# Experts scatter straight into the output; 36 of 64 head blocks computed beside the attention, their rows added behind the last scatter

## The diff under test

Stages three and four receive `out` and use it in place of `acc`: the residual is stored into it and the experts scatter into it, where rows beyond the last token are dropped by a bounds check. The fifth stage's copy is gone. Beside the attention 36 blocks are computed instead of 32, spread evenly at 17 steps each over the 640 steps; the reciprocal of the sum moves from GpSimd (a power of -1) to VectorE, and three input buffers are used instead of two. Beside the experts remain 28 blocks, of which GpSimd multiplies 8 heads instead of 12 and VectorE 8 instead of 4. The adds of pairs between the scatters are gone; 16 of them, over 32 blocks, follow the last scatter.

```diff
-        minus_one = sb("p2_minus_one", [P, H])
+        weighed_at = lambda m: 18 + 17 * m
+        MAXIMA_AT = {11 if m == 0 else weighed_at(m) - 14: m for m in range(P2_BLOCKS + 1)}
+        PROBS_AT = {weighed_at(m) - (2 if m == 0 else 4): m for m in range(P2_BLOCKS)}
...
-                step(nc.gpsimd.tensor_tensor(head_inv[:, :], head_sum[:, :, 0], minus_one[:, :], ALU.pow), before + 9)
...
+            for m in range(2):
+                score_heads(m)
+            shift_heads(0)
+            for m in range(P2_BLOCKS):
+                weigh_heads(m)
+                if m + 1 < P2_BLOCKS:
+                    shift_heads(m + 1)
+                if m + 2 < P2_BLOCKS:
+                    score_heads(m + 2)
+                if m in DIVIDED_AFTER:
+                    divide(DIVIDED_AFTER[m])
...
+                if m:
+                    dve.wait_ge(head_summed, m)
+                    if m >= 2:
+                        dve.wait_ge(head_done, 2 + m - 1)
+                    nc.vector.reciprocal(head_inv[:, :], head_sum[:, :, 0]).then_inc(head_inverted, 1)
...
-                sp.dma_start(acc_v[b, c], res[:, c % 2, :, :]).then_inc(res_stored[c % 2], 16)
+                sp.dma_start(out_v[b, c], res[:, c % 2, :, :]).then_inc(res_stored[c % 2], 16)
...
-    NB = T // P - HEAD_BLOCKS
+    NB = T // P - P2_BLOCKS
+    acc = out_v.rearrange("b c p t d -> (b c t p) d")
-    HP = 12
+    HP = 8
-    PIECES = {2: (6, 6), 3: (4, 4, 4)}
+    PIECES = {2: (4, 4), 3: (3, 2, 3)}
...
             def add_tile(n):
                 pool.wait_ge(y_copied, n + 1)
                 if n:
                     pool.wait_ge(y_added, 16 * RT * n)
-                if pairs[0]:
-                    pool.wait_ge(pair_added, 16 * pairs[0])
...
-                        compute_op=ALU.add).then_inc(y_added, 16)
+                        bounds_check=T - 1, oob_is_err=False, compute_op=ALU.add).then_inc(y_added, 16)
...
             for n in range(N_TILE):
                 if n:
                     add_tile(n - 1)
-                ...
-                add_pair(ADDED[n], n)
+                if n in WEIGHED:
+                    weigh(*WEIGHED[n])
             add_tile(N_TILE - 1)
             pool.wait_ge(y_added, 16 * RT * N_TILE)
-            pool.wait_ge(pair_added, 16 * NB // 2)
+            for u in range(2):
+                pool.wait_ge(oh_stored[u], 16 * NB // 2)
+            for k in range(HEAD_BLOCKS // 2):
+                add_pair(k)
+            pool.wait_ge(pair_added, 16 * HEAD_BLOCKS // 2)
...
 def phase5_combine(nc, apart, res_v, attn_v, pos_v, gates_v, expert_rows, out_v):
-                    eng.dma_start(out_v[b, c].rearrange("p t d -> t p d"), acc[b, c]).then_inc(stored[i], 16)
+    route(*SHARED["route"], out_v)
+    experts(*SHARED["experts"], out_v)
+    SHARED["stack"].close()
```

More of the change, by code:

```diff
@@ L60 @@
 UNITS = HEAD_BLOCKS // 2
+MORE_BLOCKS = 4
+P2_BLOCKS = HEAD_BLOCKS + MORE_BLOCKS
 RW = D + 2
@@ L66, in block_of, with early_block @@
     return 4 * (m // 2) + 2 * half + m % 2
+def early_block(m):
+    return block_of(m, 0) if m < HEAD_BLOCKS else block_of(m - MORE_BLOCKS, 1)
 def wait_apart(eng, sem, value, apart):
@@ L798, in phase2_attend @@
         spread = sb("p2_spread", [P, S // 2])
-        head_in = sb("p2_head_in", [P, 2, 3, H, DH])
+        head_in = sb("p2_head_in", [P, 3, 3, H, DH])
         terms = sb("p2_terms", [P, H, H, DH])
@@ L827, in phase2_attend @@
         ones_set = sem("p2_ones_set")
-        head_loaded = [sem(f"p2_head_loaded{s}") for s in range(2)]
+        head_loaded = [sem(f"p2_head_loaded{s}") for s in range(3)]
         head_steps = sem("p2_head_steps")
@@ L832, in phase2_attend @@
         head_shifted = sem("p2_head_shifted")
+        head_summed = sem("p2_head_summed")
+        head_inverted = sem("p2_head_inverted")
         head_probs_done = sem("p2_head_probs_done")
@@ L840, in phase2_attend, with stored_at @@
         block = ctx.enter_context(nc.Block())
-        HEADS_AT = (12, 14)
         INVERSE_AT = 10
-        HEADS_STORED_AT = (12, 20)
+        weighed_at = lambda m: 18 + 17 * m
+        MAXIMA_AT = {11 if m == 0 else weighed_at(m) - 14: m for m in range(P2_BLOCKS + 1)}
+        PROBS_AT = {weighed_at(m) - (2 if m == 0 else 4): m for m in range(P2_BLOCKS)}
+        def stored_at(m):
+            n, i = divmod(weighed_at(m) + 10, N_STEP)
+            return N_STEP * n + (i // 2 if i < 26 else 20 if i < 31 or n == UNITS - 1 else N_STEP)
+        HEADS_STORED_AT = {stored_at(m): m for m in range(P2_BLOCKS)}
+        assert len(HEADS_STORED_AT) == P2_BLOCKS
+        assert max(MAXIMA_AT) < UNITS * N_STEP and max(HEADS_STORED_AT) < UNITS * N_STEP
+        DIVIDED_AFTER = {max(m for m in range(P2_BLOCKS) if weighed_at(m) < N_STEP * (n + 2) + 2): n for n in range(UNITS - 1)}
+        assert len(DIVIDED_AFTER) == UNITS - 1
         def turn_of(s, i):
@@ L893, in store_values, with load_heads, store_heads @@
                 store_quotient(sp, o, raw, n, quotient_steps)
[L895 to L901, removed]
+            def load_heads(m):
+                if m >= 3:
+                    sp.wait_ge(head_done, 2 + m - 2)
+                sp.dma_start(head_in[:, m % 3, :, :, :].rearrange("p i h d -> p (i h d)"), head_qkv[early_block(m)]
+                             ).then_inc(head_loaded[m % 3], 16)
+            def store_heads(m):
+                sp.wait_ge(head_done, 2 + m + 1)
+                sp.dma_start(attn_rows[early_block(m)], head_o[:, m % 2, :, :].rearrange("p h d -> p (h d)")
+                             ).then_inc(head_stored[m % 2], 16)
             sp.sem_inc(loaded[0], N_LOAD)
@@ L905, in _ @@
             sp.sem_inc(neg_stored, 64)
-            for u in range(2):
-                load_heads(u, u)
+            for m in range(3):
+                load_heads(m)
             set_ones(sp, k6[2], ones, ones_set)
@@ L920, in _ @@
                         load_sums(n - 1)
[L921 to L925, removed]
+                    if N_STEP * n + i in HEADS_STORED_AT:
+                        m = HEADS_STORED_AT[N_STEP * n + i]
+                        store_heads(m)
+                        if m + 3 < P2_BLOCKS:
+                            load_heads(m + 3)
                     for c in range(NC - 1):
@@ L945, in _ @@
             nc.gpsimd.memset(piece_max[:, :, :, :, :], -3e38)
[L946 to L956, removed]
+            nc.gpsimd.memset(neg_max[:, :], 0.0).then_inc(consts, 1)
@@ L958, in step, with score_heads @@
+            taken = [0]
+            def step(ins):
+                taken[0] += 1
                 ins.then_inc(head_steps, 1)
-                wait_apart(pool, head_steps, count, apart)
-            def score_heads(m, u, loads, before):
-                wait_apart(pool, head_loaded[u], 16 * loads, apart)
+                pool.wait_ge(head_steps, taken[0])
+            def score_heads(m):
+                u, slot = m % 2, m % 3
+                pool.wait_ge(head_loaded[slot], 16 * (m // 3 + 1))
@@ L964, in score_heads @@
                 step(nc.gpsimd.tensor_tensor(
[L965 to L968, removed]
+                    terms[:, :, :, :], head_in[:, slot, 0, :, :].unsqueeze(2).to_broadcast([P, H, H, DH]),
+                    head_in[:, slot, 1, :, :].unsqueeze(1).to_broadcast([P, H, H, DH]), ALU.mult))
@@ L969, in score_heads @@
+                for width in (8, 4, 2):
                     step(nc.gpsimd.tensor_tensor(terms[:, :, :, 0:width], terms[:, :, :, 0:width],
-                                                 terms[:, :, :, width:2 * width], ALU.add), before + 2 + k)
-                    width //= 2
+                                                 terms[:, :, :, width:2 * width], ALU.add))
                 nc.gpsimd.tensor_tensor(head_s[:, u, :, :], terms[:, :, :, 0], terms[:, :, :, 1], ALU.add
                                         ).then_inc(head_scored, 1)
-                wait_apart(pool, head_scored, m + 1, apart)
@@ L976, in shift_heads @@
-            def shift_heads(m, u):
-                wait_apart(pool, head_max_done, m + 1, apart)
+                pool.wait_ge(head_scored, m + 1)
+            def shift_heads(m):
+                u = m % 2
+                pool.wait_ge(head_max_done, m + 1)
                 nc.gpsimd.tensor_tensor(head_s[:, u, :, :], head_s[:, u, :, :],
@@ L980, in shift_heads, with weigh_heads @@
                                         ).then_inc(head_shifted, 1)
-            def weigh_heads(m, u, stores, before):
-                wait_apart(pool, head_probs_done, m + 1, apart)
+            def weigh_heads(m):
+                u = m % 2
+                pool.wait_ge(head_probs_done, m + 1)
+                if m:
+                    pool.wait_ge(head_inverted, m)
+                src = head_p[:, u, :, :]
+                for width in (8, 4, 2):
+                    step(nc.gpsimd.tensor_tensor(head_sum[:, :, 0:width], src[:, :, 0:width], src[:, :, width:2 * width], ALU.add))
+                    src = head_sum[:, :, :]
```

(114 more changed lines are left out.)

## The program it belongs to

```python
x  = L0_attn_x                       # (4, 2048, 256): 8192 tokens of 256
xn = layernorm(x)
x  = x + heads_attn(xn) + ffn(xn)

def heads_attn(xn):                  # for each token alone: 16 heads against 16 heads
    Q, K, V = rope(xn@Wq+bq), rope(xn@Wk+bk), xn@Wv+bv      # (b, s, 16, 16)
    score = einsum('bsid,bsjd->bsij', Q, K) / 4
    return einsum('bsij,bsjd->bsid', softmax(score), V)

def ffn(x):
    x = x + mla(rmsnorm(x))          # causal attention over 2048 tokens, 16 heads of 16
    return x + moe(rmsnorm(x))       # top 2 of 8 experts, 256 -> 512 (silu) -> 256
```

## Baseline

| what | us |
|---|---|
| median of three runs (lowest to highest) | 2885.27 (2885.18 to 2887.36) |
| profiled execution, its own time / its span | 2890.86 / 2889.0 |
| 1000 to 1500 us (attention units): PE / DVE / ACT / POOL busy | 479.29 / 457.64 / 361.62 / 429.90 |
| 2300 to 2800 us (expert tiles): PE / DVE / ACT / POOL busy | 448.69 / 457.91 / 241.85 / 389.29 |
| idle of TensorE ahead of the tiles' transposes, until their rows landed (2170 to 2889 us) | 80.9 |
| VectorE's ten operations on one block beside the experts, means added up (4.36+4.43+0.42+0.42+0.34+0.21+1.21+0.24+4.42+0.42) | 16.5 |

### One profiled run, no edit

One profiled execution on the slowest core, in us unless ns is written; L12 is line 12 of the kernel. 1 busy time (PEld: TensorE's weight loads), 2 busy tenths in 40 slices (PEclk: granted clock), 3 DMA queues, 4 the chain that ended last, 5 costly groups with the idle time before them and its releaser, 6 DMA issues. The chain is left out here.

```text
span 2889.0 us, 58374 instructions
## 1 busy us (share of the span) xinstructions
PE 2543.6 (88%) x21356; PEld 1302.9 (45%) x21356; DVE 2236.6 (77%) x3720; ACT 1606.6 (56%) x2421; POOL 2113.7 (73%) x1196
## 2 busy tenths in 40 slices
PE   7999878999999999999999999996673988988892
PEld 4544432333333333333333333224563877777782
DVE  5557858899889988998899989902563899889970
ACT  2322225677777777777777777684442544444441
POOL 4543339698889888988898889884675777778772
PEclk9999999999999999999999999997775999999996
DMA  5785552133233323332333232105865565566555
GB/s 179 228 251 196 170 183 60 49 80 93 53 85 87 93 53 85 87 93 53 84 87 93 54 85 77 44 19 161 263 213 172 116 126 124 122 127 131 126 91 145
DMA packets 235945, 334.91 MB, mean 116 GB/s; under 512 B 30024, under 2 KB 175272, under 8 KB 234920
## 3 DMA queue, kind: packets, MB, share of 16 engines
q1 hardware_dynamic: 208072, 287.54, 34.4%
q0 software_dynamic: 27360, 39.73, 8.0%
q10 hardware_dynamic: 256, 4.19, 0.4%
HBM read 246.96 MB, written 154.04 MB: 139 GB/s over the span
## 5 line engine op out<-in xcount | busy, mean ns | idle before, releaser
L1047 DVE TENSOR_REDUCE p_piece_max<-p_ring 128x1 f32<-128x512 f32 (+3 forms) x2160 | 1293.2, 654 | 136.8 <-PE p_ring L157 66.8
L1105 ACT ACTIVATE p_probs<-p_st 128x1024 f32<-128x1024 f32 (+3 forms) x1280 | 1078.8, 897 | 413.9 <-PE p_st L1168 215.7
L1168 PE MATMUL p_st<-unit_q,unit_k 64*128 64x512 bf16 (+3 forms) x3520 | 432.7, 348 | 39.5 <-ACT p_probs L1105 23.2
L1186 PE MATMUL p_pv<-p_probs,unit_vg 128*32 128x512 f32 (+3 forms) x3520 | 412.1, 543 | 0.0
L1855 POOL DMA_INDIRECT acc<-p_y,p_rows x142 | 223.3, 1573 | 142.7 <-issue 56.1
L170 PE MATMUL p_ring<-unit_k,unit_q 64*128 64x512 bf16 (+3 forms) x1600 | 271.4, 352 | 27.9 <-DVE p_piece_max L1047 25.4
L964 POOL TENSOR_TENSOR p_terms<-p_head_in 128x4096 f32<-128x4096 f32 x32 | 282.9, 8839 | 8.9 <-DMA p_head_in<-head_qkv 4.6
L985 POOL TENSOR_TENSOR p_terms<-p_head_p,p_head_in 128x4096 f32<-128x4096 f32 x32 | 283.3, 8853 | 3.6 <-ACT p_head_p L1112 3.6
L2020 PE MATMUL p_y_ps<-p_w,p_hid 128*128 128x256 f32 x1136 | 276.8, 400 | 0.0
L969 POOL TENSOR_TENSOR p_terms<-p_terms 128x2048 f32<-128x2048 f32 (+2 forms) x96 | 252.7, 2632 | 17.4 <-POOL p_terms L969 11.4
L991 POOL TENSOR_TENSOR p_terms<-p_terms 128x2048 f32<-128x2048 f32 (+2 forms) x96 | 252.6, 2631 | 17.1 <-POOL p_terms L991 11.4
(11 more groups left out here) (192 smaller groups left out, 3477.5 us busy)
## 6 DMA issues: line engine op xcount, KB each, us to landing
p_w<-ffn_w SPq DMA_DIRECT2D x142, 512.0 KB
qk_parts<-p_parts SPq DMA_DIRECT2D x64, 384.0 KB, 3.6
head_qkv<-p_heads SPq DMA_DIRECT2D x16, 1536.0 KB, 6.8
p_rows<-rows_by_expert SPq DMA_DIRECT2D x71, 258.0 KB, 3.5
unit_q<-qk_parts SPq DMA_DIRECT2D x132, 128.0 KB, 3.2
unit_k<-qk_parts SPq DMA_DIRECT2D x132, 128.0 KB, 3.6
v_padded<-p_vx SPq DMA_DIRECT2D x16, 1024.0 KB, 8.0
p_head_in<-head_qkv SPq DMA_DIRECT2D x32, 384.0 KB, 4.2
```

The lines of the kernel that those rows point to most:

```text
L1047: nc.vector.tensor_reduce(piece_max[:, n % 2, h:h + heads, i, pc], ring_ps[g % RING][:, 0:heads * width].rearrange("p (h k) -> p h k", h=h ...
L1105: nc.scalar.activation(probs[:, 2 * turn_of(s, i) + u, :, 0:width], st_ps[u][:, :, 0:width], ACT.Exp).then_inc(probs_done, 1)
L1168: last = nc.tensor.matmul(st_ps[u][:, half, 0:width], k6[s][rows, PAIR * second + u, kt * P:(kt + 1) * P], q6[s][rows, PAIR * second + u, ...
L1186: last = nc.tensor.matmul(pv_ps[hh * VW:(hh + 1) * VW, skip:CT], vg[s][:, kt, hh * VW:(hh + 1) * VW], probs[:, 2 * turn_of(s, i) + hh % PA ...
```

## Measured

Faster: a run takes 3.1% less time than it did.

The changed kernel takes 2797.27 us (2796.31 to 2798.51, four runs), the one before 2886.32 us (four runs): a ratio of 0.9691, 95% interval 0.9674 to 0.9708, or 89.0 us less. Three marks divide that: the first transpose of expert rows, the last matrix product of an expert tile (both taken at their start on TensorE), and the end of the span.

The account below looks back on a forecast made before the run. TensorE was taken to bound the attention, and three close chains the expert tiles. 2885 + 5 (attention) - 35 (tiles) - 8 (end) = 2847 us, range 2822 to 2872.

Parts of the forecast that it names:

- The step that failed: Beside the experts, 71 tiles at about 8.4 us would take 7.9 us each: minus 35 us.
- the 36.0 us of wait: Beside the experts, GpSimd's wait ahead of scatters that came from the pair adds, as read from the profile before.
- a block on VectorE at 17.7 us: Beside the experts, VectorE would have 28 blocks of about 17.7 us, 496 us instead of 528.
- Three chains: Beside the experts: VectorE's 16.5 us per block, GpSimd's scatters, products and pair adds, VectorE's 45.6 us waiting for GpSimd's products.
- TensorE's wait for rows as a shadow of the other chains: Beside the experts, TensorE's 80.9 us of waiting for rows were taken as the shadow of the three chains.
- The attention: TensorE bounds; GpSimd's about 41 us per block just fits in 40.9; 5 us allowed for waits and added reciprocals.
- the 2.9 of the power: In the attention, GpSimd's power of 2.9 us per block goes, leaving about 41 of some 43 us.
- The end: After the tiles, the 29.7 us copy and about 6 us of waits go, 16 adds take 28 us: gain 8 us.
- the 1.7 us for one add's transfer: At the end, each of the 16 adds of 256 KB was assumed to take perhaps 1.7 us to transfer.
- The way to the other side: Adds not overlapping, 66 us, GpSimd behind in the attention, tiles bound by scatters: about 2920 us; chance of slower 0.06.

## Review

### Why the prediction was right about the direction and too low in the gain

2847 us was forecast, with 2822 to 2872 as the range; 2797.3 us was measured. The direction was right. The gain was 89.0 us instead of 38. The stretch of the 71 expert tiles is taken from the first transpose of their rows to the last product.

- **The main cause: the adds of pairs between the scatters had held the expert tiles, and behind them stood VectorE's blocks.** The 71 tiles shrank from 609.7 to 537.3 us. With nothing but the adds moved behind the last scatter, the kernel before took 566.0 us for them (-43.7). The changed kernel with 12 heads on GpSimd, as before, which adds the move of four blocks to the attention and the direct output, took 530.2 (-35.8). The new split of heads then cost some 7 us again. Blocks and adds help each other: with the adds left between the scatters, the four blocks alone brought 21.0 us (588.7), and even that with two adds fewer in the loop.
- **The step that failed: the tiles would come down from 8.4 to 7.9 us each, 35 us.** They came down by 72.4 us. The forecast named the adds, but had only the 36.0 us of wait that the profile puts down to them as their price, and a rate of 8.4 us to start from. The stretch of 71 tiles was 609.7 us, 8.6 us per tile, so the start was 0.2 us too low, 13 us in all. And 7.6 us per tile were reached, not 7.9, another 24 us. The forecast put a block on VectorE at 17.7 us, from means added up to 16.5 us before and 1.2 us for four more heads. Measured were 17.2 us: before, the same ten operations, whose records overlap a little, followed each other in 16.1 us where nothing held them, and the product with 8 heads took 2.28 us and not twice 1.21. From the second block on VectorE ran nearly without waits, busy 395.33 of 400 us. 28 blocks at 17.2 us, spread over 64 tiles, are 7.5 us per tile.
- **Three chains were called close together, without saying which one was the limit.** In the kernel before it was GpSimd's. One tile's scatter followed the last after 7.1 us (the median with a product of 6 heads in between), and after 12.6 us (the mean of 16) where an add stood there. ScalarE had a tile's result ready 7.0 us before its scatter started (median over tiles 5 to 65), in the changed kernel 1.0 us: GpSimd was the late one, and no longer is. The 36.0 us show only part of what the adds cost. They are the waits ahead of 10 of the 16 scatters that follow an add, and the other 6 are put down to ScalarE; yet all 16 scatters started 0.8 us after their add had landed, and ScalarE's result had been ready for 5.7 us or more. The idle time ahead of all 16 is 56.2 us, and ahead of the adds themselves, mostly until the scatter had landed, another 17.7 us.

GpSimd in the kernel before, from one tile's scatter across an add to the next (12.83 us; the bracket of the last line names ScalarE, but the add had landed at 2468.4 us and the result been ready since 2461.4):

```profile
2456.39 1.58 POOL L1855 DMA_INDIRECT acc<-p_y,p_rows  x1 [0.17 <-issue]
2458.27 1.57 POOL L1855 DMA_INDIRECT acc<-p_y,p_rows  x1 [0.31 <-issue]
2459.61 2.60 POOL L1838 TENSOR_TENSOR p_pv<-p_pr,p_qkv 128x1024 f32<-128x1024 f32 x1
2463.97 0.90 POOL L1865 DMA_DIRECT2D acc<-attn_rows  x1 [1.75 <-DMA acc<-p_y,p_rows]
2464.55 1.61 POOL L1838 TENSOR_TENSOR p_pv<-p_pr,p_qkv 128x512 f32<-128x512 f32 x1
2469.22 1.65 POOL L1855 DMA_INDIRECT acc<-p_y,p_rows  x1 [3.05 <-ACT p_y L1983]
```

- **TensorE's wait for rows as a shadow of the other chains: right.** It fell from 80.9 to 28.4 us, and 27.8 us of either are the first tile's.
- **The attention: 5 us more were allowed, none were needed.** The forecast had GpSimd busy some 43 us per block and at about 41 us after (43 less the 2.9 of the power is 40); by the profile's busy times it was 41.4 us (429.90 of 500 us, two blocks in 96.2 us) and then 37.9 us (462.83 of 500 us, one block in 40.9 us), so it fitted with more room than was said. The attention's last product started at 1968.1 us before and at 1965.9 us after. With one block in 19 steps it was 1964.5 and 1961.9 us in two kernels, and 1967.8 to 1968.1 us in three kernels with the changed kernel's attention unaltered. The 6.5 us by which the experts start earlier are of the same kind: those last three started them at 2224.2, 2224.9 and 2228.9 us.
- **The end: 8 us were forecast, 15.7 measured.** The copy as 29.7 us and the 16 adds as 28 us (measured 27.3) were right in size. But the 1.7 us for one add's transfer had been assumed without a row behind it (the only add whose landing was read took 4.1 us), so that it came out is in part luck. The waits that go with the last pair add and the change of stage were put at 6 us and were 13: the last product reached its scatter after 2.1 us instead of 10.9, and what follows the scatter began after 4.9 instead of 9.3 us.
- **The way to the other side, adds of 4.1 us each one after another: did not come.** They overlapped, at 1.7 us each with the last landing.

The Trainium skill, Perfetto Trace Analysis, "Identifying the Most-Contended Engine", says to optimise first the engine with the highest occupancy. Here that agrees with the kernel after, where VectorE had 395 of 400 us. In the kernel before it points to VectorE as well: in 2300 to 2700 us GpSimd was busy 311 us, VectorE 366 and TensorE 357. Yet there the chain through GpSimd was the limit, since part of it is waiting for transfers to land, and taking the adds out of it brought 43.7 us with VectorE's work unchanged. The Trainium skill, DMA: Bandwidth & Descriptors, "Rules for kernel authors", says that a write which lands between an accumulating DMA's read and its write of the same bytes is lost, and that one must wait for the earlier DMA's semaphore. So adds in the loop must carry both waits; no run here took one away.

### What to carry to other kernels

Where a chain alternates between an engine and transfers that must land, count its cycle from start to start in the timeline, not by busy time: an add of 0.9 us of issue lengthened the scatters' chain by about 5.5 us. A wait for several things is put down to one of them, so compare the start behind it with the landing of each. Before moving such an operation out, find the second longest chain. With VectorE's blocks or TensorE close behind, the adds' removal brought 44 to 58 us, and where VectorE was already the limit it brought nothing (600.9 to 600.8 us) and only made the end 20 us longer. When two chains are close, relieve both in one change: the four blocks brought 21 us alone and 36 with the adds gone, and the attention took them without a loss that can be told from the spread, since GpSimd had room there.

### What the runs showed of the hardware

Adding transfers without waits between them overlap well. Sixteen DRAM to DRAM adds of 256 KB were issued in 12.83 us and landed 27.3 us after the first issue, 154 GB/s of added data (4.19 MB in 27.3 us), though one alone took 4.1 to 5.7 us (median 4.7) to land. In the row of them GpSimd's issue is longer (mean 2991 ns, against a median of 881 ns apart), and the times overlap, so that the sum of the means says nothing of the cost.

In the loop a scatter started 0.8 us after the add that it waited for had landed, in all 16 cases of the kernel before.

VectorE's product grew by less than its size: 1214 ns with 1024 elements per partition, 2281 ns with 2048.
